# Recurrent layer with mixed adapters on eight cores: the order of the two halves' code, the opening, the row buffers and the mix slots

### Which function is being tuned?

```python
# x: (4, 4096, 1024) f32
xn = _layernorm(x, axis=-1)
k = einsum('bsd,ed->bse', xn, Wk); v = einsum('bsd,ed->bse', xn, Wv)
r = sigmoid(einsum('bsd,ed->bse', xn, Wr))
decay = exp(-exp(time_decay)); eu = exp(time_first); kv = k * v
# scan over the 4096 positions of each sequence, per channel:
#   wkv = state + eu * kv_t ;  state = decay * state + kv_t
s = einsum('bsd,ed->bse', r * wkv, Wo)
# eight of 32 adapters, mixed into one matrix by their weights:
g = silu(einsum('k,kod,bsd->bso', weights, W[ids], xn) + einsum('k,ko->o', weights, b[ids]))
return x + s * g
```

### What was edited?

The odd cores' branch becomes the first branch of the If. The loads of the first four row tiles and of the constants are issued ahead of the If. The second half takes statistics three slots ahead (`lead`), where both halves had two, and has seven row buffers in its ring (the first half three). Its mix slots are spread, and the loads of its r weights and `w_o` are moved. In the opening the four tiles are transposed into four PSUM banks, VectorE copies them (ScalarE a half of the fourth), and TensorE multiplies zeros before and between the transposes; the first weight block is asked for once row tile 1 has landed, the others after the four scales, and the mix blocks after the opening's transposes. In warm chunks the copy of the carry ahead of the scan's result is left out.

```diff
-N_HEAD = 6
+N_ROWS = 9
+LOOKAHEAD = 4
...
+    def rows_at(self, t):
+        if t < self.ring_from:
+            return t
+        return self.ring_from + (t - self.ring_from) % (N_ROWS - self.ring_from)
+    def rows_before(self, t):
+        if t < N_ROWS:
+            return None
+        return t - (N_ROWS - self.ring_from)
...
-FIRST = Half(0, 5, list(range(12, 38, 2)) + [44, 52, 60], [], [28, 32],
+FIRST = Half(0, 5, 2, 6, list(range(12, 38, 2)) + [44, 52, 60], [], [28, 32],
...
-SECOND = Half(5, 3, list(range(12, 38, 3)) + list(range(44, 63, 3)), [31, 34], [44, 48],
+SECOND = Half(5, 3, 3, 2, [13, 17, 21, 25, 29, 33, 37, 40, 43, 46, 49, 51, 54, 57, 60, 62],
+              [26, 30], [50, 56],
...
+    head_bank = [pt[:], pm[:].bitcast(BF16), pr[0][:].bitcast(BF16), pr[1][:].bitcast(BF16)]
+    last_head_bank = pv[0][:].bitcast(BF16)
...
     def tensor_program(e, half):
+        def spin(count):
+            for _ in range(count):
+                mm = e.matmul(pk[0][:], wst[0][:, 0:P], wst[0][:, 0:CH],
+                              start=True, stop=True)
+            return mm
...
-            if t:
-                e.wait_ge(a_xnt, t)
+            if t > TPC:
+                e.wait_ge(a_xnt, t - TPC)
...
+        e.wait_ge(v_warm, 1)
+        spin(16)
         e.wait_ge(q_ident, 16)
         for t in range(TPC):
-            transposes(t)
+            transposes(t, head_bank[t], head_bank[t] if t < TPC - 1 else last_head_bank)
+            mm = spin(3)
+        mm.then_inc(t_warm, 1)
...
     def vector_program(e, half):
-        stats(0)
+        e.memset(wst[0][:, 0:CH], 0.0).then_inc(v_warm, 1)
+        e.memset(carry[:], 0.0).then_inc(v_zero, 1)
+        for t in range(TPC):
+            stats(t)
+        for t in range(TPC):
+            e.wait_ge(t_tr, t + 1)
+            first, bank = (0, head_bank[t]) if t < TPC - 1 else (NB // 2, last_head_bank)
+            e.tensor_copy(transposed(half, t, first),
+                          bank.rearrange("p (d t) -> p d t", t=P)[:, first:NB]
+                          ).then_inc(v_xnt, 1)
         e.wait_ge(q_cst, 16)
...
-                e.tensor_copy(y_sb[n % 2][:, 0:1], carry[:, eb:eb + 1]).then_inc(v_head, 1)
+                if m >= 0:
+                    e.tensor_copy(y_sb[n % 2][:, 0:1], carry[:, eb:eb + 1]).then_inc(v_head, 1)
...
-                t = tile_at(n + 2, half.tiles())
+                t = tile_at(n + half.lead, half.tiles())
                 if t is not None:
                     stats(t)
...
     def scalar_program(e, half):
-        e.dma_start(out=s_cst[:], in_=d_cst).then_inc(q_cst, 16)
-        e.dma_start(out=s_ident[:], in_=d_identb).then_inc(q_ident, 16)
...
+        for t in range(TPC):
+            normalize(t)
+        e.wait_ge(t_tr, TPC)
+        e.copy(transposed(half, TPC - 1, 0, NB // 2),
+               head_bank[TPC - 1].rearrange("p (d t) -> p d t", t=P)[:, 0:NB // 2]
+               ).then_inc(a_head, 1)
         e.wait_ge(v_neg, 1)
         e.activation(s_dec[:], s_expd[:], AF.Exp).then_inc(a_consts, 1)
-        for t in range(TPC):
-            normalize(t)
-            if t:
-                keep_transposed(t - 1)
-        keep_transposed(TPC - 1)
...
     def sync_program(e, half):
-        for t in range(half.tiles()):
-            row = t * P
-            if t >= N_HEAD + 3:
-                e.wait_ge(a_norm, t - 2)
-                e.wait_ge(q_x[t % 3], 16 * (t // 3 - N_HEAD // 3))
-            elif t >= TPC:
+        for t in range(TPC, half.tiles()):
+            before = half.rows_before(t)
+            if before is None:
                 e.wait_ge(q_w[t - 2], 16)
+            else:
+                e.wait_ge(a_norm, max(before, t - LOOKAHEAD) + 1)
+                e.wait_ge(q_x[half.rows_at(t)], 16 * half.rows_use(before))
+            load_rows(e, t, half.rows_at(t))
...
     def gpsimd_program(e, half):
-        scale_and_shift(0)
-        scale_and_shift(1)
+        e.wait_ge(q_x[1], 16)
         load_w(0)
-        scale_and_shift(2)
-        load_w(1)
-        scale_and_shift(3)
-        for eb in range(2, NB):
+        for t in range(TPC):
+            scale_and_shift(t)
+        for eb in range(1, NB):
             load_w(eb)
+        e.wait_ge(t_warm, 1)
         load_mix(0)
         load_mix(1)
...
-        with e.If(e.partition_id() % 2 == 0):
+        with e.If(e.partition_id() % 2 == 1):
+            program(e, SECOND)
+        with e.Else():
             program(e, FIRST)
-        with e.Else():
-            program(e, SECOND)
...
         @block.scalar
         def _(e):
+            e.dma_start(out=s_cst[:], in_=d_cst).then_inc(q_cst, 16)
+            e.dma_start(out=s_ident[:], in_=d_identb).then_inc(q_ident, 16)
             either(e, scalar_program)
         @block.sync
         def _(e):
+            for t in range(TPC):
+                load_rows(e, t, t)
             either(e, sync_program)
```

More of the change, by code:

```diff
@@ L35, with __init__ @@
 class Half:
-    def __init__(self, n_warm, n_main, mix_slots, wr_slots, wo_slots, ahead, rest):
+    def __init__(self, n_warm, n_main, lead, ring_from, mix_slots, wr_slots, wo_slots, ahead, rest):
         self.n_warm = n_warm
@@ L44, in __init__ @@
         self.n_chunk = n_warm + n_main
+        self.lead = lead
+        self.ring_from = ring_from
         self.mix_at = {slot: u for u, slot in enumerate(mix_slots)}
@@ L55, in tiles, with rows_use @@
         return TPC * self.n_chunk
+    def rows_at(self, t):
[6 more added lines that the diff above has]
+        return t - (N_ROWS - self.ring_from)
+    def rows_use(self, t):
+        return 1 if t < N_ROWS else 1 + self.rows_use(self.rows_before(t))
 def tr_slot(t):
@@ L132, in build_program @@
     s_nmr = [sb(f"s_nmr{i}", [P, 1], F32) for i in range(2)]
-    head_rows = [outr[2 + t // 2][:].bitcast(F32)[:, (t % 2) * D:(t % 2 + 1) * D]
-                 for t in range(N_HEAD)]
+    row_buf = [outr[2 + i // 2][:].bitcast(F32)[:, (i % 2) * D:(i % 2 + 1) * D]
+               for i in range(6)] + [xbuf[i][:] for i in range(3)]
     kept_s = w_kvr[:].bitcast(F32)
@@ L138, in build_program @@
     out_sb = [kv_sb[0][:], kv_sb[1][:], y_sb[0][:, 0:CH], y_sb[1][:, 0:CH]]
-    def rows_of(t):
-        return head_rows[t] if t < N_HEAD else xbuf[t % 3][:]
     pk = [es.enter_context(nc.psum_tensor(f"pk{i}", [P, CH], F32)) for i in range(2)]
@@ L151, in build_program @@
     q_ident = sem("q_ident")
-    q_xh = [sem(f"q_xh{i}") for i in range(N_HEAD)]
-    q_x = [sem(f"q_x{i}") for i in range(3)]
+    q_x = [sem(f"q_x{i}") for i in range(N_ROWS)]
     q_w = [sem(f"q_w{i}") for i in range(NB)]
@@ L159, in build_program @@
     q_out = [sem(f"q_out{i}") for i in range(4)]
+    t_warm = sem("t_warm")
     t_tr = sem("t_tr")
@@ L173, in build_program @@
     a_wm = sem("a_wm")
+    a_head = sem("a_head")
     a_keep = sem("a_keep")
     a_silu = sem("a_silu")
+    v_warm = sem("v_warm")
+    v_xnt = sem("v_xnt")
     v_setup = sem("v_setup")
@@ L194, in build_program, with transposed, transposes @@
     g_nmr = sem("g_nmr")
[L196 to L200, removed]
-    def tensor_program(e, half):
-        def transposes(t):
+    head_bank = [pt[:], pm[:].bitcast(BF16), pr[0][:].bitcast(BF16), pr[1][:].bitcast(BF16)]
+    last_head_bank = pv[0][:].bitcast(BF16)
+    def transposed(half, t, lo=0, hi=NB):
+        c, tb = divmod(t, TPC)
+        return (xnt[half.xnt_slot(c)][:].rearrange("p (d t) -> p d t", t=CH)
+                [:, lo:hi, tb * P:(tb + 1) * P])
+    def tensor_program(e, half):
+        def spin(count):
[3 more added lines that the diff above has]
+            return mm
+        def transposes(t, bank, upper):
             e.wait_ge(a_norm, t + 1)
-            if t:
-                e.wait_ge(a_xnt, t)
+            if t > TPC:
+                e.wait_ge(a_xnt, t - TPC)
             for db in range(NB):
-                tr = e.transpose(pt[:, db * P:(db + 1) * P],
+                to = bank if db < NB // 2 else upper
+                tr = e.transpose(to[:, db * P:(db + 1) * P],
                                  xn[t % 2][:, db * P:(db + 1) * P], s_ident[:])
@@ L239, in tensor_program @@
             rows = xnt[half.xnt_slot(c)]
-            e.wait_ge(a_xnt, TPC * (c + 1))
+            if c:
+                e.wait_ge(a_xnt, TPC * c)
+            else:
+                e.wait_ge(a_head, 1)
+                e.wait_ge(v_xnt, TPC)
             for eb in range(NB):
@@ L258, in tensor_program @@
                 if t is not None:
-                    transposes(t)
+                    transposes(t, pt, pt)
                 if n in half.mix_at:
@@ L297, in stats @@
         def stats(t):
-            wait_rows(e, t)
+            e.wait_ge(q_x[half.rows_at(t)], 16 * half.rows_use(t))
             if t >= 2:
@@ L302, in stats @@
                 e.bn_stats(s_st[t % 2][:, 6 * h:6 * (h + 1)],
-                           rows_of(t)[:, h * CH:(h + 1) * CH]).then_inc(v_stat, 1)
```

(30 more changed lines are left out.)

### What did one profiled run look like?

The page is one execution under the profiler, slowest core; times in us unless marked ns, Lnnn a source line. Parts: engine busy times, 40 slices in busy tenths (PEclk is TensorE's granted clock), DMA queues, the critical chain, the costliest instruction groups (busy, mean ns, idle before and its releaser), DMA issues.

```text
span 431.1 us, 6575 instructions; the slowest of 8 cores (396.3 to 431.1 us)
## 1 busy us (share of the span) xinstructions
PE 380.2 (88%) x1984; PEld 172.9 (40%) x1984; DVE 254.1 (59%) x461; ACT 148.0 (34%) x198; POOL 66.8 (15%) x129
## 2 busy tenths in 40 slices
PE   0039885889989899998999999999999999999996
PEld 0024442334434344443444444444444444444442
DVE  0424854576766776676677777775666644333333
ACT  0261352443344434443454443433222231222111
POOL 0170212112231132312211222120000000000000
PEclk9999996999999999999999999999999999999999
DMA  2389998124917757399931396549310034544531
GB/s 61 151 123 182 218 198 207 49 87 64 225 66 168 176 118 168 81 212 225 183 92 56 72 226 147 98 87 242 70 32 0 2 99 146 146 148 147 170 99 74
DMA packets 16652, 55.14 MB, mean 128 GB/s; under 512 B 2016, under 2 KB 2016, under 8 KB 14304
## 3 DMA queue, kind: packets, MB, share of 16 engines
q0 software_dynamic: 4800, 25.17, 33.9%
q1 hardware_dynamic: 11520, 29.37, 20.8%
q10 hardware_dynamic: 288, 0.10, 0.1%
HBM read 73.50 MB, written 6.29 MB: 185 GB/s over the span
## 4 chain that ended last, share of the span: by engine, by line
PE 51%; DMA 12%; DVE 12%; issue 11%; POOL 8%; ACT 3%; DVEq 1%; ACTq 1%; POOLq 0%; SPq 0%
PE pv L214 20%; PE pk L214 10%; PE pr L214 10%; PE pk L282 10%; DMA w_kvr<-w 6%; DVE s_st L302 5%; DMA xbuf<-x 5%; DVE y_sb L348 5%; POOL s_nmr L500 4%; POOL s_rstd L497 3%; DMA s_cst<-cst 2%; ACT k_sb L425 2%; PE pt L208 1%; DVE s_mv L307 1%; PE pm L227 1%
## 5 line engine op out<-in xcount | busy, mean ns | idle before, releaser
L214 PE MATMUL pk<-xnt,w_kvr 128*128 128x512 bf16 x512 | 124.5, 387 | 2.7 <-ACT xnt L402 2.7
L214 PE MATMUL pv<-xnt,w_kvr 128*128 128x512 bf16 x512 | 122.0, 381 | 0.0
L342 DVE TENSOR_TENSOR kv_sb<-k_sb,pv 128x512 f32<-128x512 f32 x64 | 44.0, 687 | 75.0 <-PE pv L214 40.6
L348 DVE TENSOR_TENSOR_SCAN y_sb<-s_dec,carry,kv_sb 128x512 f32<-128x512 f32 x64 | 82.2, 1285 | 2.9 <-DVE kv_sb L342 0.4
L214 PEld LDWEIGHTS pv<-xnt,w_kvr 128*128 128x128 bf16 x512 | 50.5, 99 | 61.8 <-issue 2.4
L214 PEld LDWEIGHTS pk<-xnt,w_kvr 128*128 128x128 bf16 x512 | 48.4, 99 | 63.3 <-issue 13.3
L208 PE MATMUL pt<-s_ident,xn 128*128 128x128 bf16 x256 | 21.1, 230 | 44.1 <-ACT xn L396 37.9
L396 ACT ACTIVATE xn<-xbuf,s_nmr,s_rstd 128x1024 bf16<-128x1024 f32 x26 | 32.2, 1240 | 75.9 <-POOL s_nmr L500 75.5
L425 ACT COPY k_sb<-pk 128x512 f32<-128x512 f32 x64 | 37.1, 580 | 40.2 <-PE pk L214 40.2
L214 PE MATMUL pr<-xnt,w_kvr 128*128 128x512 bf16 x192 | 45.4, 379 | 0.0
L282 PE MATMUL pk<-xnt,w_m 128*128 128x512 bf16 x192 | 45.4, 379 | 0.0
(11 more groups left out here) (35 smaller groups left out, 171.9 us busy)
## 6 DMA issues: line engine op xcount, KB each, us to landing
wst<-wsel POOLq DMA_DIRECT2D x16, 1024.0 KB, 10.2
xbuf<-x SPq DMA_DIRECT2D x26, 512.0 KB, 8.8
xbuf<-xt SPq DMA_DIRECT2D x24, 256.0 KB, 3.1
w_kvr<-w POOLq DMA_DIRECT2D x8, 512.0 KB, 13.4
outr<-x SPq DMA_DIRECT2D x6, 512.0 KB, 9.0
yt<-kv_sb SPq DMA_DIRECT2D x12, 256.0 KB, 2.1
yt<-y_sb SPq DMA_DIRECT2D x12, 256.0 KB, 2.1
w_kvr<-w POOLq DMA_DIRECT2D x2, 1024.0 KB, 15.0
```

Of the source, the lines that this page charges most:

```text
L214: mm = e.matmul(bank[:], weights[:, base + db * P: base + (db + 1) * P], moving[:, db * CH:(db + 1) * CH], start=(db == 0), stop=(db == NB ...
L342: e.tensor_tensor(out=kv_sb[n % 2][:], in0=k_sb[n % 2][:], in1=pv[n % 2][:], op=ALU.mult).then_inc(v_kv, 1)
L348: e.tensor_tensor_scan(out=y_sb[n % 2][:, 1:1 + CH], data0=s_dec[:, eb:eb + 1].broadcast_to((P, CH)), data1=kv_sb[n % 2][:], initial=carry ...
```

### What were the times without the change?

| | us |
|---|---|
| time, median of 3 runs (lowest to highest) | 432.38 (430.97 to 432.53) |
| the profiled execution's own time | 432.64 |
| span of its slowest core (core 5) | 431.1 |
| spans of cores 0, 2, 4, 6 (first half) | 396.3, 397.6, 400.2, 396.8 |
| spans of cores 1, 3, 5, 7 (second half) | 429.5, 429.8, 431.1, 429.6 |
| core 5: TensorE busy | 380.2 (88%) |
| core 5: VectorE busy | 254.1 (59%) |
| core 5: ScalarE busy | 148.0 (34%) |
| core 5: GpSimd busy | 66.8 (15%) |

### Faster or slower?

| | before | after |
|---|---|---|
| time, us | 432.0 (431.0 to 432.5, 4 runs) | 411.9 (411.3 to 413.3, 4 runs) |
| spans of cores 1, 3, 5, 7 | 429.5, 429.8, 431.1, 429.6 | 409.1, 408.1, 410.0, 408.0 |
| spans of cores 0, 2, 4, 6 | 396.3, 397.6, 400.2, 396.8 | 399.7, 398.5, 399.0, 398.1 |

What follows compares the result with a forecast made beforehand. Odd cores set the time, with TensorE the limit where it is fed; savings of 13 + 4 + 9.5 = 26.5 us give about 406 us, range 397 to 415, with even cores bounding this at about 404.

Steps and rivals of the forecast that it cites:

- the opening: Odd cores up to the first product: its start moves from 31.11 us to about 18 us, 13 us saved.
- the first two chunks: Stage where weights, mix blocks and rows share the DMA engines: 4 of the 11 us TensorE lost are saved.
- the later waits: Transposes' 11.2 us of waits for normalized rows after 80 us: one more slot removes nearly all, 9.5 us saved.
- the odd cores bound the time: Whole kernel: odd cores set the time, core 5 spanning 431.1 us against 400.2 on core 4.
- the even cores' limit: Even cores' span: 400.2 us, plus up to 8.6 for code now second, less some 5 from the opening, about 404.
- the order of the code: Opening of odd cores: second half's code first, with row loads ahead of the branch, gives most of 8.6 us.
- four banks and two copying engines: Opening's transposes and copies: four banks and copies on two engines save about 1.5 us for each of three tiles.
- the earlier weights and the larger ring: First two chunks: weights start earlier and seven buffers ask for rows sooner, bytes unchanged; 4 of 11 us saved.
- the forecast's way to a slower time: VectorE blocks on row loads three slots ahead, 20 us in each of two chunks; near 436 us, slower 0.02.

### Why the forecast of 406 us was near, and why it was 6 us too low

The forecast was: 13 us from the opening, 4 from the first two chunks, 9.5 from the waits after them, 406 us in all. The kernel took 411.9. Two parts of the change are enough for the whole gain. The odd cores, which set the time, run their code from the first branch: alone this took the kernel before from 431.7 to 422.6 us. And their statistics run three slots ahead: with this added the time was 410.3 us, and with this alone undone in the changed kernel it was 424.2. The third slot has no substitute in the change; the place of the code has one: with the first half's code put back into the first branch of the changed kernel, and so with the loads still ahead of the If and the new opening kept, the time was 414.1 us, only 2.2 more.

That the result lies 6 us from the forecast is partly luck. By the terms judged below, for core 5, the forecast was 3.0 us too high for the opening, 3.9 too high for the first two chunks, left out 2.9 at the end, and was 4.4 too low for the later waits.

**That the odd cores bound the time: right.** They span 408 to 410 us, the even ones 398 to 400. The forecast had put the even cores' limit at 404 us, with up to 8.6 us more for their code in the second branch and 5 less for the new opening. Their first product came 3.2 us later (core 4: 21.04 to 24.23 us), their last stage ended 3 us earlier (core 4: 3.1 us from the start of its last addition to the end, in place of 6.3), and the limit lay at 400.

**The opening, forecast at 13 us: the mechanism was right for the order of the code, and the size of the rest was wrong.** Measured on core 5: 31.11 to 21.14 us, 10.0. With the branches exchanged and nothing else it was already 21.35 on this core (21.25 to 21.55 on all odd cores), so the order of the code alone gives 9.8 us here, where the forecast took most of 8.6 for it and for the loads ahead of the If together. With those loads ahead of the If the order gives less: in the changed kernel with the order put back the odd cores' first products began at 22.6 to 24.5 us. There the constants are no longer what ScalarE waits for; its own code begins only at 11.3 to 12.9 us. The forecast added some 4.5 us for four banks and two copying engines. These did shorten the way from the first transpose to the first product, from 9.87 us (11.38 to 21.25, core 3 with the branches exchanged alone) to 6.88 (14.26 to 21.14, core 5 after), but on core 5 that way began 2.9 us later: GpSimd works in order, and the weight load that it now issues first waits for the second row tile, which landed at 10.1 us, while the first tile's statistics were ready at 8.54. The first scale began at 11.45 us. On cores 3 and 7 the rows came sooner, and the first product started at 18.3 and 18.4 us; the slowest core is the one that counts.

The rows took longer to land, likely because all cores now ask for them at once: each has issued its four loads by 3.7 us, where with the branches exchanged alone the even cores spread theirs over 4.8 to 7.3 us from 3.0 us on. Issue to landing of the four loads on core 1, min, median and max, with the branches exchanged alone and in the changed kernel:

```profile
DMA to landing us min/median/max: 4.2/5.6/6.8
...
DMA to landing us min/median/max: 6.3/9.0/10.4
```

By the Trainium skill, HBM Reference, section Specifications (TRN2), the two cores of a domain share its bandwidth. The two lines agree with this, as do the medians of all odd cores (5.5 to 6.0 us, then 6.9 to 9.1), though no run here loads rows on one core of a pair alone.

**The first two chunks, forecast at 4 us: wrong, 0.1 us.** The bytes are the same, as the forecast said, but it then gave the earlier weights and the larger ring credit for asking sooner. The ninth tile's load doesn't wait for a buffer at all; it waits for the seventh weight block, and then shares the DMA engines with two mix blocks that were asked for before it. It began at 43.36 us and took 18.45, and the transposes followed the landing by 5.5 us, as before (72.00 to 77.51, and 61.97 to 67.45). With these two mix blocks asked for later, on both halves, and nothing else changed, the statistics of that tile moved to 54.07 us and the time to 406.2: this was the term that the forecast had wanted, and it hung on what shares the DMA engines, not on buffers.

The new opening also left the DMA engines nearly idle in front of this stage. Stretches of 5 us (the last three columns are granted clock, DMA share, GB/s), core 5 of the changed kernel, then core 3 with the branches alone exchanged:

```profile
15.00:20.00 5.00, 4.85 (x34) 3.03 (x33) 2.05 (x4) 3.01 (x3) 4.25 (x11) 0.66 0.21 23
...
15.00:20.00 5.00, 2.16 (x18) 1.55 (x16) 0.00 (x0) 3.74 (x5) 4.52 (x10) 1.00 1.05 170
```

The second to eighth weight block are now asked for from 17.23 us on, behind all four scales; there the second was asked for at 14.29. So with the first products up to 3 us earlier, the ninth tile was no earlier: its statistics began at 60.0 to 62.0 us, against 59.0 to 59.6 with the branches alone exchanged and 59.7 to 60.4 with the third slot added. Once the branches are exchanged, the opening, the ring and the mix together gave nothing: 411.9 us against 410.3 without them.

**The later waits, forecast at 9.5 us: right, and more.** From the tenth slot to the last product core 5 took 333.2 us in place of 347.2, 13.9 less, and with the third slot alone undone the kernel took 12.4 us more. The profile before had put 11.2 us down to waits for normalized rows after 80 us; the gaps between one product's last matmul and the transposes were somewhat longer than the waits that were put down to them. Two slots of warm-up work, 7 us, did not suffice for a chain through VectorE, GpSimd and ScalarE; one slot more removed every wait. That the same third slot would cost in the stage bound by DMA, the forecast's way to a slower time, did not show: with two slots that stage ended no sooner (ninth tile's transposes at 66.35 us on core 1, and at 66.31 with three).

**What the forecast did not have: 3 us at the end.** From the last product to the end of the span core 5 took 8.9 us in place of 6.0. That is the price of the first branch: the 3 us went with the branch when the two were exchanged (the last section has the rows). It takes a part of what its place gives at the start. Sum for core 5: 10.0 + 0.1 + 13.9 - 2.9 = 21.1 us, which is 431.1 less 410.0.

### What carries over to other kernels?

When two halves of a program stand in the branches of an If, give the first place to the cores that set the time, and count both ends: the second branch starts late, the first one leaves late. Here this was worth 9.1 us with the loads inside the branches, and 2.2 with the loads ahead of the If and the new opening; no run has the loads ahead of the If alone. Where a stage is bound by DMA, ask of each transfer what it shares the engines with and whether that is needed before it; more buffers and an earlier first product gave nothing here, and asking for a block of later use after the urgent one gave 5.7 us. Where a chain through three engines feeds a fourth, count the slots that it needs from end to end: a wait of 0.5 to 1.6 us in front of each tile was worth 12 us in all.

### What was not expected of the hardware?

**The first branch pays at its end.** Start of a core's last addition, and the rest of its span:

| core, kernel | its code stands | last addition | span | rest |
|---|---|---|---|---|
| 5, before | second | 427.98 | 431.1 | 3.1 |
| 4, before | first | 393.86 | 400.2 | 6.3 |
| 5, after | first | 403.98 | 410.0 | 6.0 |
| 4, after | second | 395.93 | 399.0 | 3.1 |
| 3, before, branches exchanged | first | 414.46 | 420.8 | 6.3 |
| 3, after, branches exchanged back | second | 408.75 | 411.9 | 3.1 |

The rest goes with the branch, whichever half stands in it: over all eight cores of the eight kernels it is 3.0 to 3.2 us for the second branch and 6.0 to 7.6 for the first. In the last 7 us of core 5 after the change the instruction queues moved data, before the change they moved none. The parts of the DMA view of core 5, changed kernel, 403 to 411 us:

```profile
q14 instruction: 5, 0.04, 1.5%
q8 instruction: 1, 0.02, 0.8%
```

So what ends late is likely the fetch of the code behind the second branch. By the Trainium skill, Runtime: NRT & Kernel Launch, section Instruction fetch mechanics, a taken branch whose target is outside the pages held waits for a fetch by DMA. The trace agrees at both ends, as far as it shows these packets: on queue 14 every core whose code stands first moved none of them in its first 12 us and 4 or 5 in its last 7, and every core whose code stands second moved 4 to 7 at the start and at most 2 at the end.

**And the second branch starts later when rows are in flight.** GpSimd's first instruction of its own program, on core 5 before (second branch) and on core 4 before (first branch); then on core 4 after, now in the second branch, with the rows asked for ahead of the If:

```profile
5.85 0.10 POOL L516 MEMSET s_half<- 128x1 f32 x1 [5.17 <-issue]
...
2.72 0.10 POOL L516 MEMSET s_half<- 128x1 f32 x1 [2.03 <-issue]
...
11.46 0.10 POOL L560 MEMSET s_half<- 128x1 f32 x1 [10.77 <-issue]
```

GpSimd's second branch began 3 us after its first one where the rows were asked for inside it, and 7.6 us after it (core 5 after: 3.87) where they had been asked for ahead. That the row loads hold up the fetch of the code is argued from this and not tested: no run moved the loads alone.
